# Two-layer graph convolution with expert layer: output store on SyncE's queue, second-layer one-hots tile by tile, odd block opened one expert product later

## The diff under test

Three edits, all in the code's layer 1. The store of pair r leaves ScalarE's stream; SyncE issues it in turn r + 4 of its own loop, which runs ahead of the others, between the loads for the even and the odd block. The one-hots of a block are made by 18 instructions of 128x64, as in layer 0, where one instruction of 128x1152 made them. TensorE opens the odd block behind the second expert's up product and not before it, so each run of three tiles of this block comes one expert product later, and the last one behind down product 2.

```diff
+BEHIND = 4
...
-            with sp.Fori(1, PAIRS) as p:
+
+            def store_out(r, n=P):
+                sp.wait_ge(y_acc, 2 * START + (r + 1) * EXPERTS)
+                sp.dma_start(out[bass.ds(r * P, n), :], o[0:n, :]).then_inc(out_done, 16)
+
+            def second_layer(p, r=None):
                 for h in range(2):
                     load_edges(h, p + PAIRS, p)
                     load_inv(h, p + PAIRS, p)
+                    if h == 0 and r is not None:
+                        store_out(r)
                 load_nodes(p - 1)
+
+            with sp.Fori(1, BEHIND) as p:
+                second_layer(p)
+            with sp.Fori(BEHIND, PAIRS) as p:
+                second_layer(p, p - BEHIND)
+            store_out(PAIRS - BEHIND)
             load_nodes(PAIRS - 1, LAST)
+            for r in range(PAIRS - BEHIND + 1, PAIRS):
+                store_out(r, LAST if r == PAIRS - 1 else P)
             sp.wait_ge(out_done, 16 * (START + PAIRS))
...
-                if r is not None:
-                    act_.wait_ge(y_acc, 2 * START + (r + 1) * EXPERTS)
-                    act_.dma_start(out[bass.ds(r * P, n), :], o[0:n, :]).then_inc(out_done, 16)
...
-            dense(r=PAIRS - 1, n=LAST)
-            act_.wait_ge(out_done, 16 * (START + PAIRS))
+            dense(r=PAIRS - 1)
...
-                    if layer == 0:
-                        for k in range(TILES):
-                            last = v.tensor_scalar(hot[:, h, k, :], iota_b[:, :], rel[:, h, k:k + 1], None,
-                                                   ALU.is_equal)
-                    else:
-                        last = v.tensor_tensor(hot[:, h, :, :],
-                                               iota_b[:, :].unsqueeze(1).broadcast_to([P, TILES, COLS]),
-                                               rel[:, h, :].unsqueeze(2).broadcast_to([P, TILES, COLS]),
+                    for k in range(TILES):
+                        last = v.tensor_scalar(hot[:, h, k, :], iota_b[:, :], rel[:, h, k:k + 1], None,
                                                ALU.is_equal)
...
                 ups(0)
+                ups(1)
                 more = open_block(y, 1)
-                ups(1, RUN)
                 downs(0, RUN)
                 ups(2, RUN)
...
                 ups(3, RUN)
-                downs(2)
+                downs(2, RUN)
                 ups(4)
```

More of the change, by code:

```diff
@@ L742, in deviation, with dense @@
                 sc.activation(std[:, :], mv[:, 1:2], ACT.Sqrt, bias=eps_col[:, :]).then_inc(ln_std, 1)
-            def dense(a=None, r=None, n=P):
+            def dense(a=None, r=None):
                 if r is not None:
@@ L990, in mix_bases, with one_hots @@
                     ins.then_inc(mixed_ready, 1)
-            def one_hots(layer, h, G):
+            def one_hots(h, G):
                 with dve.If(general):
@@ L1110, in first_layer @@
             def first_layer():
-                one_hots(0, 0, 0)
-                one_hots(0, 1, 0)
+                one_hots(0, 0)
+                one_hots(1, 0)
                 for h in range(2):
@@ L1115, in first_layer @@
                     if h == 0:
-                        one_hots(0, 0, 1)
+                        one_hots(0, 1)
                 mix_bases(0, 0)
-                one_hots(0, 1, 1)
+                one_hots(1, 1)
                 base = ch.base + ch.n
@@ L1123, in body @@
                     if more:
-                        one_hots(0, 0, p + 1)
+                        one_hots(0, p + 1)
                     scale(0, 1, p, p)
@@ L1128, in body @@
                     if more:
-                        one_hots(0, 1, p + 1)
+                        one_hots(1, p + 1)
                 per = 4 + (R - 1)
@@ L1145, in body @@
                         plain(1)
-                        one_hots(1, 0, x + PAIRS)
+                        one_hots(0, x + PAIRS)
                     if r is not None:
@@ L1175, in body @@
                         plain(3)
-                        one_hots(1, 1, x + PAIRS)
+                        one_hots(1, x + PAIRS)
                     if r is not None:
@@ L1189, in second_layer @@
                 plain(1)
-                one_hots(1, 0, PAIRS)
+                one_hots(0, PAIRS)
                 plain(3)
-                one_hots(1, 1, PAIRS)
+                one_hots(1, PAIRS)
                 scale(1, 0, PAIRS, 0)
```

## The computation

```python
def _rgcn_conv(x, edge_index, edge_type, basis, comp, root, bias):
    W = jnp.einsum('rb,bde->rde', comp, basis)
    h = jnp.einsum('nd,rde->nre', x, W)
    src, dst = (edge_index[0], edge_index[1])
    msg = h[src, edge_type]
    seg = dst * R + edge_type
    sums = jax.ops.segment_sum(msg, seg, num_segments=n * R)
    cnt = jax.ops.segment_sum(jnp.ones((msg.shape[0],), msg.dtype), seg, num_segments=n * R)
    mean = sums / jnp.maximum(cnt, 1.0)[:, None]
    agg = mean.reshape(n, R, -1).sum(axis=1)
    return agg + x @ root + bias

h = jax.nn.relu(_rgcn_conv(x, edge_index, edge_type, basis0, comp0, root0, bias0))
h = jax.nn.relu(_rgcn_conv(h, edge_index, edge_type, basis1, comp1, root1, bias1))
ht = jnp.einsum('nd,tde->nte', h, lin_w)        # the type's projection is taken, lin_b added
...
for e in range(E):                              # ffn on the layer-normed sum; w_full: top 2 of 8
    h = jax.nn.gelu(jnp.einsum('bsd,dh->bsh', xn, W1[e]) + b1[e], approximate=False)
    y_e = jnp.einsum('bsh,hd->bsd', h, W2[e]) + b2[e]
    y = y + y_e * w_full[..., e, None]
```

## The kernel as it stood

| | |
|---|---|
| time, median of 3 runs | 5928.22 us (5927.8 to 5929.86) |
| the profiled execution's own time | 5912.31 us |
| its span | 5909.7 us |
| PE busy | 4154.2 us (70%) |
| POOL busy | 3255.2 us (55%) |
| DVE busy | 3133.1 us (53%) |
| ACT busy | 888.0 us (15%) |
| mean granted TensorE clock | 0.752 of full speed |

### One profiled run, no edit

How to read it: one execution, slowest core, us unless ns; L and a number is a source line. 1 busy time by engine, 2 the same in 40 slices (tenths; PEclk the granted TensorE clock), 3 DMA queues, 4 the chain that set the end, 5 groups by cost and what they waited for, 6 DMA issues and landing times.

```text
span 5909.7 us, 120928 instructions
## 1 busy us (share of the span) xinstructions
PE 4154.2 (70%) x38021; PEld 3485.2 (59%) x38022; DVE 3133.1 (53%) x8191; ACT 888.0 (15%) x2493; POOL 3255.2 (55%) x3382
## 2 busy tenths in 40 slices
PE   2556555556555555555388888888888888888889
PEld 1344444444444444444277777777777777777778
DVE  5455565555555655565344545454554554545444
ACT  4000000000000000000022222222222222222223
POOL 1656666656656665654655555555555555555551
PEclk7555555555555555555599999999999999999999
DMA  6455444444444444443544444444444444444441
GB/s 206 140 149 149 130 131 128 131 127 131 128 128 130 128 131 129 131 129 99 146 124 119 126 125 120 123 121 122 126 125 121 121 130 120 126 125 120 124 125 33
DMA packets 344925, 750.11 MB, mean 127 GB/s; under 512 B 128549, under 2 KB 168032, under 8 KB 344581
## 3 DMA queue, kind: packets, MB, share of 16 engines
q0 software_dynamic: 215360, 663.86, 39.5%
q1 hardware_dynamic: 115341, 68.82, 4.5%
q10 hardware_dynamic: 14076, 16.04, 0.8%
HBM read 719.10 MB, written 29.35 MB: 127 GB/s over the span
## 4 chain that ended last, share of the span: by engine, by line
PE 44%; issue 24%; another core or an unknown queue 15%; DVE 13%; ACT 2%; DMA 1%; DVEq 0%; ACTq 0%; SPq 0%; POOL 0%; POOLq 0%
PE bank L1339 11%; PE bank L1439 9%; PE bank L1426 9%; PE bank L1371 4%; DVE mixed L985 4%; PE bank L1335 4%; DVE scaled L1022 2%; PE bank L1399 2%; PE bank L1400 2%; DVE hot L1000 2%; DVE inv L1015 1%; DVE root_sb L1101 1%; PE bank L1367 1%; ACT act L736 1%
## 5 line engine op out<-in xcount | busy, mean ns | idle before, releaser
L561 POOL DMA_INDIRECT slot<-table,idx x3354 | 3243.3, 967 | 2508.4 <-issue 1019.8
L1339 PE MATMUL bank<-hot,slot 128*128 (+1 forms) x21168 | 1406.4, 215 | 642.1 <-issue 613.5
L1339 PEld LDWEIGHTS bank<-hot,slot 128*128 128x128 bf16 x21168 | 1071.3, 110 | 793.9 <-issue 735.0
L1426 PE MATMUL bank<-root_sb,ffn_w 128*128 128x128 f32 x6272 | 887.8, 297 | 89.5 <-issue 54.7
L1426 PEld LDWEIGHTS bank<-root_sb,ffn_w 128*128 128x128 f32 x6272 | 832.0, 209 | 125.9 <-issue 77.2
L1439 PE MATMUL bank<-ffn_w,act 128*128 128x256 f32 x3136 | 820.5, 399 | 67.5 <-issue 43.5
L1335 PE MATMUL bank<-hot,ones_b 128*128 x1764 | 404.2, 229 | 614.7 <-issue 448.7
L1439 PEld LDWEIGHTS bank<-ffn_w,act 128*128 128x128 f32 x3136 | 585.5, 196 | 195.8 <-issue 106.8
L1335 PEld LDWEIGHTS bank<-hot,ones_b 128*128 128x128 bf16 x1764 | 183.5, 104 | 877.0 <-issue 798.3
L1371 PE MATMUL bank<-mixed,basis_sb 128*128 128x128 f32 x3136 | 517.6, 318 | 110.6 <-issue 104.9
L1014 DVE TENSOR_SCALAR inv<-bank 128x512 f32<-128x512 f32 x98 | 67.7, 690 | 975.8 <-remote 667.5
(11 more groups left out here) (157 smaller groups left out, 2224.3 us busy)
## 6 DMA issues: line engine op xcount, KB each, us to landing
slot<-table,idx POOLq DMA_INDIRECT x3354
inv<-inv_d SPq DMA_DIRECT2D x98, 256.0 KB
table<-ffn_w SPq DMA_DIRECT2D x7, 1344.0 KB, 5.5
table<-parts ACTq DMA_DIRECT2D x49, 192.0 KB
ffn_w<-in_L_ffn_W_dram SPq DMA_DIRECT2D x16, 512.0 KB
root_sb<-in_x_dram SPq DMA_DIRECT2D x48, 128.0 KB
out_dram<-root_sb ACTq DMA_DIRECT2D x48, 128.0 KB
ffn_w<-in_x_dram SPq DMA_DIRECT2D x6, 896.0 KB, 6.9
```

What stands on the lines that cost most here:

```text
L561: gp.indirect_dma_start(out=slot[:, k, :], out_offset=None, in_=table[layer], in_offset=bass.IndirectOffsetOnAxis(ap=idx[:, h, k:k + 1], a ...
L1339: last = t.matmul(S[f][:, at], slot[:, k, q * D + f * P:q * D + (f + 1) * P], oh, start=(k == 0 and q == 0), stop=(k == TILES - 1 and q == ...
L1426: last = t.matmul(HP[e % 2][:, c * P:(c + 1) * P], w1_sb[:, e, k, c * P:(c + 1) * P], xnT[:, k, :], start=(k == 0), stop=(k == HALVES - 1))
```

## A guess before measuring

The prediction took TensorE, the second layer's busiest engine, and its stops, above all at seams between pairs, to set the time. Of a possible 105 us it counted 63 us, as some would return as other waits: 5865 us, range 5825 to 5925.

## Measured

The edit cost 1.9% of the run time.

The changed kernel takes 6053.97 us (median of 9 runs, 6040.9 to 6070.87), beside 5933.14 us (median of 10) for the kernel before on the same chip. The ratio is 1.0194, with a 95% interval of 1.0172 to 1.0215: about 120 us slower, where 63 us less were forecast.

A forecast was written before the change was run, and what follows sets the result against it.

The forecast's parts named there:

- ScalarE, rid of the store, starts the first gelu of a pair earlier, and TensorE's 0.93 us stop goes at 48 seams (45 us).: Seam between pairs, second layer: table loads during the last products, gelu follows its up product at once; about 45 us gained.
- Up product 1 straight behind up product 0 hides the gelu.: Start of a pair, second layer: TensorE's up product 1 covers a gelu of 1.1 us, so the 0.93 us stop goes.
- The later opening of the odd block hides the wait for its scaling (up to 36 us).: Odd block opened behind up product 1: hides its scaling wait, 7.6 us in ten pairs, at most 36 us gained.
- A shorter stop gives back up to 24 us of slower down products.: Eight down products after the stop, 2.98 instead of 1.99 us in some pairs: at most 24 us back, if half the pairs.
- The longer one-hots cost little.: VectorE, second layer: one-hots grow from 1.36 to about 2.76 us a block, 137 us in all; little counted, VectorE half idle.
- The store on SyncE's queue comes at nearly the same moment.: Output store of a pair: SyncE issues it at nearly the same moment as before; no time given for it.
- The strongest way to the other side: Seam: first gelu starts at TensorE's semaphore, three tiles come behind the down product; 58 us more, 5986 us; slower overall 0.12.

## Looking back

### Why the prediction was wrong

The main cause: the change moved a chain of GpSimd's gathers over the turn, and TensorE's semaphore updates are held while such a chain runs. (The turn is TensorE's transposition of a pair's layer-normed rows; ScalarE scales its result, and TensorE's next product, the logits that choose the experts, waits for that.) Moving the last three tiles of the odd block behind down product 2 frees their slots one product later, and the five gathers of the last two runs then run from 3 us before the turn's end to 3 us past it. ScalarE got the turn 4.25 us late (median), and TensorE stood 149.5 us in 43 pairs ahead of the logits, where it stood 4.4 us in all before. The changed kernel with one more wait on GpSimd, which puts the last of these gathers behind the turn, ran at 0.9952 of before instead of 1.0194. The kernel before, with nothing changed but GpSimd's gathers put over the turn, ran at 1.0243.

Two steps of the prediction failed. It counted the move of the odd block's tiles as pure gain, with no term for the gathers that follow the tiles; that left out 145 us of new wait. And it counted 45 us for a stop that comes to 21.6 us in all, and that did not go. Step by step:

- *ScalarE, rid of the store, starts the first gelu of a pair earlier, and TensorE's 0.93 us stop goes at 48 seams (45 us).* The first half holds at most seams: in the kernel before, the gelu started straight behind the store and the table load in 32 of 46, and with the store moved alone in none of 45. But TensorE's stop did not go. The two neighbouring seams from which the 0.93 us were read belong to the other 14, where the gelu waited for TensorE's held update: it started 0.99 us after a chain of gathers had ended. All of TensorE's waits for a gelu were 21.6 us (26 of them), and with the store moved alone 25.6 us (25), as the first gelu then started right behind TensorE's update in 42 of 45 seams. That kernel took 0.9977 of before, 13 us less and not 45 us.
- *Up product 1 straight behind up product 0 hides the gelu.* It did not: TensorE's waits for a gelu were 39.9 us (28 of them) in the changed kernel. With the order of TensorE's products changed alone, the store still in ScalarE's stream, they were 83.4 us (41), and the gelu came straight behind the table load in 29 of 42 seams; in the changed kernel it never did. So the store's move took off what the new order had exposed. How much of the difference is its doing wasn't measured: the two edits together, without the one-hots, weren't run, and the one-hots alone have 56.4 us (46) of this wait.
- *The later opening of the odd block hides the wait for its scaling (up to 36 us).* Right as far as it goes: this wait of TensorE's, 32.2 us in 28 before, is gone in the changed kernel, and with the order changed alone as well. What the step left out is the cost: each run of tiles that comes later frees its slots later, and the gathers into them moved over the turn.
- *A shorter stop gives back up to 24 us of slower down products.* The other way round, as a longer stop came in. In one pair the up product behind the new wait took 3.09 us at a mean granted clock of 0.62, where one ahead of it took 2.03 us at 1.00, and the mean granted clock of the second layer fell from 0.92 to 0.90. TensorE was busy 33 us longer on the same matmuls, of the 120 us; idle time is the other 87 us. The Trainium skill, "TensorE: Matmul & The Clock Gate", section "HAM oscillation — how this bites in real kernels", tells that idle gaps in the middle of a kernel bring TensorE back to its lower clock. By that page a new wait costs more than its own length, and the trace agrees: 2.03 us became 3.09 us behind a gap of 3.31 us, and the clock fell behind 43 of the 45 stops at that place.
- *The longer one-hots cost little.* Right as to cost, wrong in that they gained: alone they took 0.9901 of before. TensorE's wait for the scaling is gone there too, and VectorE's stall at the seam of its loop, 92.1 us in 22 before, is 39.6 us in 23. Which of the two makes the 1%, and why more instructions shorten that stall, was not tried.
- *The store on SyncE's queue comes at nearly the same moment.* Nothing in the runs speaks against it: with the store moved alone the kernel was no slower.
- *The strongest way to the other side* said that TensorE's update sets the first gelu's start. That held at 14 of 46 seams before the change and at 41 of 44 after it, but its price was put on the three tiles at the seam (58 us). What was missing was the rule behind it: that updates are late where a chain of gathers runs, so that moving a run of tiles moves the lateness to other consumers.

The three edits one by one give 1.0347 x 0.9901 x 0.9977 = 1.022; together 1.0194 was measured. So the loss is the order's, reduced by the one-hots' 1%.

### What to carry to other kernels

When TensorE's steps are reordered, follow what each step frees for the other engines: here three tiles moved by one product shifted five gathers, and it was the gathers that cost. Where a consumer of a matmul starts well after the matmul's recorded end, look for a chain of GpSimd's indirect DMAs over that time and for a start about 1 us after its last one; then place the chains where nobody waits for TensorE. And before a stop seen at one seam is multiplied by the number of seams, take its sum over all of them: 0.93 us at two neighbouring seams stood for 21.6 us in the whole stretch, not for 45 us, and the gelu's start had another cause at 32 of 46.

### What the runs showed of the hardware

TensorE's matmuls went on, one behind the other, while their semaphore updates stood still: in one pair the update of an up product, of the turn and of down product 3, which ended at 4275.80, 4276.02 and 4277.75 us, all came between 4280.13 and 4280.26 us. Over the kernel before, updates with no gather begun in the 5 us ahead lagged 0.01 us (53 of them), with four gathers begun 3.13 us (319 of them, means); behind the last gather of the program none of 76 lagged. An update due in the first 1 to 1.5 us of a chain is mostly not held; when the turn ended 1.2 us into a chain it lagged 0.01 us in 44 of 44 pairs. Updates of the other engines are held too, though less often: with four or more gathers begun in the 5 us ahead, 41% of VectorE's 215 and 39% of ScalarE's 67 come over 0.6 us late, and 96% of TensorE's; with none begun, no update of any of the three does. What in the chip holds them, GpSimd's own work or the traffic of the gathers, isn't shown by these runs.

The Trainium skill, "Perfetto Trace Analysis", section "Tensor Engine Instruction (MATMUL, LD_WEIGHTS)", says that a TensorE record's end is an estimate, and that the update is pushed only when PSUM has acknowledged the writes. So the recorded end of a matmul is not the time at which others see it. The trace agrees that the two times can differ, by 0.01 us without gathers and by 4.25 us (median of 43) for the turn under them; that it is PSUM's acknowledgement that comes late there is not shown.

Twice as much VectorE time for the one-hots (2.8 us a block and not 1.36 us) made the kernel 1% faster.
